# Attention 0 with the keys in the partitions, four batches of 512 tokens, and softmax sums inverted by way of DRAM

### What is the reference?

```python
x = x + L0_xattn(layernorm(x), ctx, ctx_mask)      # changed here
x = x + L0_ffn(layernorm(x))                        # top 2 of 8 experts; its routing runs beside attention 0
x = x + L1_xattn(layernorm(x), ctx, ctx, fside)
x = x + L1_ffn(layernorm(x))

def L0_xattn(q_in, kv_in, mask):                    # 4x512x128, 4x77x128
    q, k, v = q_in @ W_Q + b_Q, kv_in @ W_K + b_K, kv_in @ W_V + b_V   # split into 16 heads of 8
    sim = einsum('bhqd,bhkd->bhqk', q, k) / sqrt(8)
    attn = softmax(where(mask, min, sim))
    return concat_heads(einsum('bhqk,bhkd->bhqd', attn, v)) @ W_O + b_O
```

### What does the change do?

Attention 0 is computed with the pairs of head and key in the partitions and a batch's 512 tokens in the free dimension. Heads are in four groups of four; group i has its 32 rows of queries and keys, so a score matmul contracts over rows 32i to 32i+31. The 308 pairs of a group are cut into three blocks (103, 103, 102). Since the maximum over keys can't be taken along partitions, scores are also computed the old way (tokens in partitions) for VectorE's maxima, one batch ahead, eight units a batch; the maxima are split into three bfloat16 parts, transposed, and added by a second matmul. The mask goes in as the bias of the exponential. The values matmul has 64 columns per head group: 32 values and 32 ones, so the sums come out in rows beside the values. For batches 0 to 2 the sums go to DRAM, come back as 64 rows of 128, are inverted there, go to DRAM eight times over and come back beside the values; for the last batch VectorE inverts them in place. In the diff, the functions stand in the order TensorE (first `tops` to `attend`), ScalarE (`exps`), VectorE (second `tops` and `attend`). The projection takes both halves of the heads. The routing of group g is spread over groups g+1 and g+2, with its row buffers doubled. The loads of keys go out first, on ScalarE's queue, and each batch of x has its own semaphore; blank fills move from GpSimd to VectorE.

```diff
-PARTS = ((0, 6), (6, 11), (11, 16))
-VC = DH + 1
+HG = H // 4
+GK = HG * KL
+KW = (103, 103, 102)
+KB = len(KW)
...
+            def invert_sums(g):
+                sp.wait_ge(sums_ready, g + 1)
+                rows = sums_d.rearrange("(c t a h) k -> a h (c t) k", t=TG, a=2, h=4)
+                for a in range(2):
+                    sp.dma_start(rows[a], heads_out[64 * a + 32:64 * a + 64:8, :].rearrange("h (n k) -> h n k", k=P)
+                                 ).then_inc(sums_out, 16)
+                sp.wait_ge(sums_out, 32 * (g + 1))
+                sp.dma_start(lanes[:], sums_d).then_inc(sums_in, 16)
+                sp.wait_ge(inverted, g + 1)
+                sp.dma_start(inv_d.rearrange("(l d) k -> l d k", d=DH), spread(lanes[:], DH, 1)).then_inc(inv_out, 16)
+                sp.wait_ge(inv_out, 16 * (g + 1))
+                W(sp, o_ready, g)
+                rows = inv_d.rearrange("(c t a r) k -> a r (c t) k", t=TG, a=2, r=32)
+                for a in range(2):
+                    sp.dma_start(den[64 * a:64 * a + 32, :].rearrange("r (n k) -> r n k", k=P), rows[a]).then_inc(inv_in, 16)
...
-                    with pool.Fori(0, G) as g:
+                    for g in range(G):
                         place_rows(k, g)
...
+            def tops(g, u):
+                t, pair = u // 2, u % 2
+                b0 = 2 if g == 0 and u % 2 else 4
+                W(pe, max_read, g * 2 * TG + u - (g == 0))
+                for i in (2 * pair, 2 * pair + 1):
+                    rows = slice(32 * i, 32 * i + 32)
+                    mm(bank(b0 + i % 2, 0, GK), queries[rows, (g * TG + t) * P:(g * TG + t + 1) * P], keys[rows, g * GK:(g + 1) * GK], stop=False)
+                for i in (2 * pair, 2 * pair + 1):
+                    rows = slice(32 * i, 32 * i + 32)
+                    last = mm(bank(b0 + i % 2, 0, GK), pick[rows, g * P:(g + 1) * P], hide[rows, :], start=False)
+                last.then_inc(max_ready, 1)
...
+            def scores(g, m, halves=(0, 1)):
+                n = g * KB + m
+                a, w = m * KW[0], KW[m]
+                groups = [2 * half + i for half in halves for i in range(2)]
+                for i in groups:
+                    if i % 2 == 0:
+                        W(pe, exp_done, 2 * (n - 1) + i // 2 + 1)
+                    rows = slice(32 * i, 32 * i + 32)
+                    mm(bank(i)[0:w, :], keys[rows, g * GK + a:g * GK + a + w], queries[rows, g * S:(g + 1) * S], stop=False)
+                if m == 0:
+                    pe.wait_ge(neg_ready, g + 1)
+                for i in groups:
+                    rows = slice(32 * i, 32 * i + 32)
+                    last = mm(bank(i)[0:w, :], sums_of[rows, a:a + w], neg_t[rows, :], start=False)
...
+            def values(g, m):
+                n = g * KB + m
+                for i in range(4):
+                    if i % 2 == 0:
+                        pe.wait_ge(exp_done, 2 * n + i // 2 + 1)
+                    c = 64 * (i % 2)
+                    last = mm(bank(6 + i // 2)[c:c + 64, :], vals[0:KW[m], ((m * B + g) * 4 + i) * 64:][:, 0:64],
+                              two(probs, n, 4 * S)[0:KW[m], i * S:(i + 1) * S], start=(m == 0), stop=(m == KB - 1))
                 last.then_inc(pv_done, 1)
...
+            def attend(g):
+                ahead, behind = g + 1 < G, g > 0
...
+                scores(g, 0)
+                if not behind:
+                    turn_xn(1, 4)
+                    make_queries(1, 5)
+                    pe.wait_ge(q_ready, 2)
+                top(0)
+                scores(g, 1, (0,))
+                top(1)
+                scores(g, 1, (1,))
...
+                if g > 1:
+                    read(1)
+                    route_rank(0, g - 2, 4)
+                    pe.wait_ge(r[0]["pos_read"], g - 1)
+                top(2)
...
+                else:
+                    pe.wait_ge(sums_ready, g)
+                values(g, 0)
+                top(3)
+                if behind:
+                    read(3)
+                    project(g - 1)
+                scores(g, 2, (0,))
+                if behind:
+                    pe.wait_ge(added, g)
+                top(4)
+                scores(g, 2, (1,))
+                top(5)
+                top(6)
+                values(g, 1)
+                top(7)
+                if behind:
+                    read(7)
+                    route_turn(0, g - 1, 4)
+                values(g, 2)
+                if behind:
+                    pe.wait_ge(r[0]["xgt_ready"], g)
+                    route_logits(0, g - 1, 4)
+                if ahead:
+                    turn_neg(g + 1)
+                if behind:
+                    pe.wait_ge(r[0]["logits_read"], g)
...
+            def exps(g, m):
+                n, w = g * KB + m, KW[m]
...
+                for half in range(2):
+                    act.wait_ge(s_done, 2 * n + half + 1)
+                    sc_.activation(two(probs, n, 4 * S)[0:w, half * 2 * S:(half + 1) * 2 * S], ps[0:w, half * 2 * S:(half + 1) * 2 * S],
+                                   ACT.Exp, bias=mask_bias[0:w, m * B + g:m * B + g + 1]).then_inc(exp_done, 1)
...
+            def tops(g, u):
...
+                v.tensor_reduce(neg_max[:, u * 8:(u + 1) * 8].rearrange("p (b h) -> p b h", b=2), s4, AX.X, ALU.max, negate=True
+                                ).then_inc(max_read, 1)
...
+            def attend(g):
...
+                if not behind:
+                    layer_norm(1)
+                    spread_vals(1)
+                    spread_vals(2)
+                    norm_emb()
+                if g > 1:
+                    route_first(0, g - 2)
+                    route_second(0, g - 2)
+                    route_chosen(0, g - 2)
+                top(0)
+                if not behind:
+                    read_emb()
+                    layer_norm(2)
+                top(1)
+                if behind:
+                    invert(g - 1)
+                if g > 1:
+                    route_place(0, g - 2, 4)
+                if not behind:
+                    layer_norm(3)
+                top(2)
+                top(3)
+                if behind:
+                    divide(g - 1)
+                    add(g - 1)
+                top(4)
+                if behind:
+                    route_moments(g - 1)
+                top(5)
+                top(6)
+                if behind:
+                    route_deviations(g - 1)
+                    route_norm(0, g - 1)
+                top(7)
+                if ahead:
+                    split(g + 1)
+                if behind:
+                    route_read(0, g - 1, 4)
+                    route_scores(0, g - 1)
...
+            divide_last()
+            add(G - 1)
+            route_moments(G - 1)
+            route_first(0, G - 2)
+            route_second(0, G - 2)
+            route_chosen(0, G - 2)
+            route_deviations(G - 1)
             route_norm(0, G - 1)
+            route_place(0, G - 2, 4)
             route_read(0, G - 1, 1)
             route_choose(0, G - 1)
             route_place(0, G - 1, 0)
```

More of the change, by code:

```diff
@@ L122, in spread, with build @@
     return ap.broadcast_to(shape)
-def build(nc, d, out, xslots, yslots):
+def build(nc, d, out, xslots, yslots, sums_d, inv_d):
     ctx = ExitStack()
@@ L211, in build @@
         norm2, inv_norm = sb("norm2", TG), sb("inv_norm", TG)
-        rows1, rows2 = sb("rows1", TG * RW), sb("rows2", TG * RW)
+        rows1, rows2 = ([sb(f"rows{c}_{n}", TG * RW) for n in range(2)] for c in (1, 2))
         rt = sb("rt", 2 * E)
@@ new lines, in _ @@
+            b4 = block4[:].rearrange("p (m h) -> p m h", h=4)
+            chain(gp.affine_select(out=b4, in_=b4, compare_op=ALU.is_ge, fill=0.0, base=0,
+                                   pattern=[[KW[0], KB], [-KL, 4]], channel_multiplier=1))
+            chain(gp.affine_select(out=b4, in_=b4, compare_op=ALU.is_ge, fill=0.0, base=KL - 1,
+                                   pattern=[[-KW[0], KB], [KL, 4]], channel_multiplier=-1))
+            for k in range(4):
+                ins = gp.affine_select(out=pick_row[:], in_=pick_row[:], compare_op=ALU.not_equal, fill=1.0, base=-32 * k,
+                                       pattern=[[-1, B]], channel_multiplier=1)
+                if k < 3:
+                    chain(ins)
@@ L447, in _ @@
+            ins.then_inc(attn_consts, 1)
+            for t in (*rows1, *rows2):
+                gp.memset(t[:].rearrange("p (t w) -> p t w", w=RW)[:, :, D:], 0.0)
+            for t in (slot_e, *ends):
+                gp.memset(t[:], 0.0)
+            for t, v in ((ones_b, 1.0), (below, 1.0), (running, 0.0), (eps, LN_EPS), (nothing, 0.0)):
                 gp.memset(t[:], v)
@@ L566, in tr, with turn_ctx @@
                 return te.transpose(o, a, ident[0:rows, 0:rows])
-            pe.wait_ge(ident_ready, 1)
-            pe.wait_ge(in_attn0, 16 * 12)
-            for b in range(B):
```

(278 more changed lines are left out.)

524 lines of the change are left out of this document (218 added, 306 removed).

### What does the profiler show before the change?

One profiled execution on the slowest core, in us unless ns is written; L12 is line 12 of the kernel. 1 busy time (PEld: TensorE's weight loads), 2 busy tenths in 40 slices (PEclk: granted clock), 3 DMA queues, 4 the chain that ended last, 5 costly groups with the idle time before them and its releaser, 6 DMA issues.

```text
span 581.0 us, 12344 instructions
## 1 busy us (share of the span) xinstructions
PE 385.4 (66%) x2611; PEld 327.8 (56%) x2613; DVE 321.6 (55%) x1290; ACT 244.3 (42%) x764; POOL 198.0 (34%) x284
## 2 busy tenths in 40 slices
PE   0668999799795875999994047442047878788710
PEld 0426877677573675898883036432037767687600
DVE  4975577556654383111110966766506677777755
ACT  1105556435351213566563013321127777777700
POOL 8370000501305051455543600555502343344423
PEclk9889999969786596999998555555559999989955
DMA  5760000100001024566663300001233545444243
GB/s 143 205 199 20 1 1 1 40 0 9 28 1 38 1 77 142 165 180 179 183 172 96 98 2 0 33 33 38 80 119 83 134 124 137 122 128 130 85 133 102
DMA packets 48920, 50.30 MB, mean 87 GB/s; under 512 B 7516, under 2 KB 34200, under 8 KB 48888
## 3 DMA queue, kind: packets, MB, share of 16 engines
q1 hardware_dynamic: 43191, 39.80, 25.6%
q0 software_dynamic: 4544, 9.61, 4.7%
q10 hardware_dynamic: 1152, 0.54, 0.3%
HBM read 37.72 MB, written 12.20 MB: 86 GB/s over the span
## 4 chain that ended last, share of the span: by engine, by line
PE 33%; DVE 22%; issue 14%; SPq 8%; DMA 7%; POOL 6%; ACT 6%; DVEq 2%; ACTq 0%; POOLq 0%
PE ps L563 27%; PE ps L566 6%; POOL xslots L493 6%; SPq L381 3%; DVE x L1564 2%; SPq L382 2%; DVE v_heads L1482 2%; SPq L375 2%; DMA xslots<-rows,row_both 2%; DMA xs<-xslots 2%; ACT v_heads L1008 1%; DVE stats L1131 1%; ACT k_heads L1076 1%; DVE v_heads L1187 1%; ACT v_heads L1015 1%
## 5 line engine op out<-in xcount | busy, mean ns | idle before, releaser
L519 POOL DMA_INDIRECT yslots<-v_heads,ret x78 | 77.9, 999 | 121.0 <-issue 34.1
L1008 ACT ACTIVATE v_heads<-ps,vec_t 128x128 f32<-128x128 f32 x312 | 89.2, 369 | 47.0 <-PE ps L563 45.5
L563 PE MATMUL ps<-w,v_heads 128*128 (+1 forms) x702 | 96.1, 277 | 8.4 <-DVE v_heads L1483 6.7
L563 PEld LDWEIGHTS ps<-w,v_heads 128*128 128x128 f32 x702 | 88.1, 195 | 13.1 <-DVE v_heads L1483 10.7
L563 PE MATMUL ps<-xs_t,w 128*128 128x128 f32 x624 | 89.2, 288 | 7.5 <-DMA w<-in_L_ffn_W 7.5
L563 PEld LDWEIGHTS ps<-xs_t,w 128*128 128x128 f32 x624 | 80.1, 201 | 9.5 <-issue 8.0
L493 POOL DMA_INDIRECT xslots<-rows,row_both x32 | 31.0, 968 | 143.8 <-DVE row_both L1367 135.3
L1471 DVE TENSOR_TENSOR v_heads<-ps,b_all 128x128 f32<-128x128 f32 x39 | 11.4, 291 | 78.4 <-PE ps L563 78.4
L566 PE MATMUL ps<-ident,xs 128*128 128x128 f32 x78 | 24.9, 319 | 42.5 <-DMA xs<-xslots 30.0
L493 POOL DMA_INDIRECT xslots<-v_heads,row_both x32 | 31.0, 970 | 57.2 <-DVE row_both L1367 39.8
L563 PE MATMUL ps<-k_heads,q_t 128*128 (+2 forms) x96 | 47.0, 574 | 0.5 <-ACT q_t L895 0.5
(11 more groups left out here) (279 smaller groups left out, 721.6 us busy)
## 6 DMA issues: line engine op xcount, KB each, us to landing
w<-in_L_ffn_W SPq DMA_DIRECT2D x78, 256.0 KB, 2.6
xs<-xslots SPq DMA_DIRECT2D x78, 66.0 KB, 1.9
k_heads<-yslots SPq DMA_DIRECT2D x8, 264.0 KB, 4.6
xn_both<-yslots SPq DMA_DIRECT2D x8, 256.0 KB, 4.4
yslots<-v_heads,ret POOLq DMA_INDIRECT x78, 2.6
x<-in_x SPq DMA_DIRECT2D x4, 256.0 KB, 3.6
out<-x SPq DMA_DIRECT2D x4, 256.0 KB, 2.6
xslots<-pads SPq DMA_DIRECT2D x8, 66.0 KB, 2.1
```

The source lines that it names most:

```text
L519: gp.indirect_dma_start(out=yslots[:, :], out_offset=bass.IndirectOffsetOnAxis(ap=ret[:, n:n + 1], axis=0), in_=ys[:, n * RW:(n + 1) * RW] ...
L563: return te.matmul(o, a, b, start=start, stop=stop, **kw)
L1008: last = sc_.activation(two(hid, j, F)[:, c * P:(c + 1) * P], bank(j % 2, c * P, (c + 1) * P), ACT.Gelu if k == 0 else ACT.Relu, bias=b1_t ...
```

### What were the times without the change?

| | before |
|---|---|
| time, median of 3 (lowest, highest) | 584.35 us (583.99, 585.14) |
| profiled execution: its own time, its span | 582.89 us, 581.0 us |
| busy share: TensorE, VectorE, ScalarE, GpSimd | 66%, 55%, 42%, 34% |
| TensorE clock granted, mean | 0.814 |
| chain that ended last: TensorE, VectorE, issue, DMA, GpSimd, ScalarE | 33%, 22%, 14%, 7%, 6%, 6% |

### What was expected?

Up to the last projection, TensorE and what must be built before attention 0 were taken as the bound. 31 + 30 + 35 + 35 + 22 = 153 us against 174, tail 50 us, gave 562 us, range 532 to 592.

### Did it help?

Run time went up by 0.61%.

The kernel became slightly slower: 587.75 us median of 20 runs against 584.99 us of before in as many; the ratio is 1.0061, 95% interval 1.0038 to 1.0083.

A forecast was written before the change was run, and what follows sets the result against it.

The forecast's parts named there:

- The early start: Start of attention 0: keys loaded first, no blocks or split values built; first scores near 31 us, against 40.1 us.
- matmuls on 32 of the 128 rows overlap: Attention 0 on TensorE: matmuls on part of the array run two at a time; four 32-row ones took 2.09 us.
- the price of a batch: Attention 0: about 25 us of TensorE a batch, about 35 for middle ones; 30, 35, 35 and 22 us summed.
- the way to the other side: Attention 0: waits idle TensorE, its clock falls to half, batches take 45 us each, ending near 610 us; slower 0.20.
- the 35 us: Middle batches of attention 0: 25 us of TensorE stretched by in-order VectorE, one maxima bank pair and the DRAM round trip.
- The end of the old attention: Old kernel's attention 0: its last projection was put at 174.2 us, against 153 us forecast for the end of values.
- The 50 us from the last values to the first expert matmul: Tail after attention 0, left at 50 us: doubled row buffers remove one scatter wait, one more group's choice falls behind attention.

### Why was the prediction wrong?

The forecast was about 21 us less, 562 us of a range from 532 to 592; the kernel took 587.75 us, 0.6% more than before.

The main cause of the outcome is TensorE's clock in the new attention. Its matmuls, interleaved with waits for other engines, ran at a mean granted clock of 0.66 from the first scores to the last add, against 0.90 in the old attention (1.00 is 2.4 GHz), so that its columns took longer: the four score matmuls that open a batch took 2.05 us at half the clock and 1.12 us at the full one. With matmuls of zeros put into the waits, and nothing taken away, the clock there rose to 0.92, that stretch fell from 159.1 to 142.9 us and the kernel from 1.0061 to 0.9821 of the time before (574.66 us). In the terms of the forecast: the values ended at 170.5 us instead of 153, and 56.9 us instead of 50 lay between them and the first expert matmul, so that a gain of 21 us became a loss of 3.

- The early start was right in kind: keys first and no block building brought the first scores to 25.6 us, where 31 was forecast and the old kernel had its first at 41.1. (The forecast took the matmul at 40.1 us for it; that one makes queries.)
- That matmuls on 32 of the 128 rows overlap was right: four of them took 1.12 us, a single one on all rows 1.02 us, both at the full clock. The Trainium skill says the same in "TensorEngine Tiling (Array Packing)", Key Properties: different tiles can execute weight loads and matmuls in parallel. The trace agrees. It shows nearly four at a time, where the forecast counted two.
- The step that failed is the price of a batch: 25 us of TensorE, stretched by waits to 30, 35, 35 and 22 us, which took the full clock for granted. Measured were 45.3, 35.6, 39.9 and 24.1 us (144.9 against 122 in all), at clocks of 0.59 to 0.74. With the waits filled the batches took 40.3, 31.9, 32.1 and 24.5 us (128.8). So with the waits filled the sum is 7 us off (the first batch, in which VectorE still norms the later ones, 10 us over, the others together 3 us under), and the other 16 of the 23 us are what the fillers won back.
- The prediction named a fall of the clock to half as the way to the other side, with 45 us a batch and 610 us. It came about in part: the first batch took 45 us. Four batches of 45 us would add up to some 620 us, not 610: 31, 180 and 50 make 261 us to the first expert matmul, 36 more than the 224.8 of before.
- The Trainium skill, in "TensorE: Matmul & The Clock Gate", Part 1, says that the throttled clock is the default and that activity releases it. The trace agrees for the long wait, in which the clock fell from 2.4 to 1.2 GHz. It does not agree at the start of the changed kernel, where the profile shows the full clock for 4.8 us before the first matmul, and it agrees less for the stretch from 100 to 112 us, in which the records show TensorE busy throughout and the clock stayed at 1.2 GHz. Matmuls on part of the array do not explain that by themselves: with zeros in the waits the same ones ran at 1.00, and in the first batch the clock rose to 1.00 between 60 and 61 us, after 5 us of nothing but such matmuls.
- The second loss is the round trip of the sums through DRAM. It was counted as hidden within the 35 us, yet TensorE waited 5.1, 2.1 and 2.0 us for its product: in the second batch 13 us passed from the first of its transfers (71.6 us) to the projection (84.8 us). Leaving it out made the changed kernel 1.7% faster (1.0061 to 0.9892), the one with zeros in the waits 1.4% (0.9821 to 0.9683), which is only just clear of noise. With zeros in the waits and no round trip the kernel takes 566.91 us, 18 us less than before, near the forecast gain, though without the division of three batches.
- The end of the old attention was misread. The projection at 174.2 us belonged to the last tile but one; the last add was at 180.0 us. And the new kernel's last division was left out of the sum: VectorE needs 9.8 us (173.35 to 183.17 us) for it, of which 7 us are reciprocals. The 50 us from the last values to the first expert matmul became 56.9 us. From the last add on, the new tail is even shorter, 42.7 against 44.5 us.

What stays open: which of TensorE's many short waits cost the clock, why it stayed at half through stretches without recorded idle time, and what the last division is worth. Filling the waits shows that the low clock was the loss; it does not show what in the new order brought it about, since the zeros also add work on the whole array. With the reciprocals of the last division left out the trace shows that tail 4 us shorter, the timed runs nothing (588.69 us).

### What carries over to other kernels?

Price a restructured TensorE stage at both clocks, and take the full one only where the new order leaves no waits: a stage that was dense (clock 0.90) and becomes interleaved with single-buffered maxima and transfers can lose by the clock all that it wins by an earlier start and matmuls side by side. A cheap test is to fill the waits with harmless matmuls; if added work raises the granted clock and makes the kernel faster, the clock was the loss. And find the end of a stage by its last instruction on the timeline, since a chain of waits may leave the stage one tile before its end.

### What did the runs show of the hardware that was not expected?

A reciprocal on VectorE of 128 x 256 float32 took 1.75 us, where a multiplication of the same shape took 0.42 us: about 6.8 ns for each element of a partition.

```profile
174.61 1.75 DVE L1369 RECIPROCAL k_heads<-k_heads 128x256 f32<-128x256 f32 x1
176.40 0.42 DVE L1370 TENSOR_TENSOR k_heads<-ps,k_heads 128x256 f32<-128x256 f32 x1
```

Of sixteen scatters that GpSimd issued in two close groups, the fourteenth took 3.31 us and its neighbours 0.95 to 0.96 us. The same one took 3.30 or 3.31 us in every trace of the changed kernel and of its variants; in the old kernel, where the two groups of eight lie 19 us apart, none took over 1.00 us. The cause is open.

```profile
210.91 0.95 POOL L520 DMA_INDIRECT xslots<-rows,row_both  x1 [0.30 <-issue]
212.17 3.31 POOL L520 DMA_INDIRECT xslots<-rows,row_both  x1 [0.30 <-issue]
215.78 0.96 POOL L520 DMA_INDIRECT xslots<-rows,row_both  x1 [0.30 <-issue]
```
